# A fused graph layer on one core: gate products in fp32r parts, a six-row degree and bias product, and router logits from the raw rows

### What is the reference?

```python
xn = _layernorm(x)
msg = jax.nn.relu(edge_in @ W1.T + b1) @ W2.T + b2
agg = jax.ops.segment_sum(msg, row, num_segments=h.shape[0])
gx = agg @ W_ih.T + b_ih
gh = h @ W_hh.T + b_hh
xr, xz, xn = jnp.split(gx, 3, axis=-1)
hr, hz, hn = jnp.split(gh, 3, axis=-1)
r = jax.nn.sigmoid(xr + hr)
z = jax.nn.sigmoid(xz + hz)
n = jnp.tanh(xn + r * hn)
h_new = (1.0 - z) * n + z * h
...
x = x + gnn(xn) + mix(xn)          # x1 below
h = _layernorm(x)
logits = h @ gate_w + gate_b
probs = jax.nn.softmax(logits, axis=-1)
idx = jnp.argmax(probs, axis=-1)
...                                # capacity 977 rows an expert, two products, gate
x = x + y
```

### Which lines change?

In `gru` the transposed sums and the gate weights are each split into an fp32r high part and an fp32r remainder, and each whole product becomes three fp32r products (high x high, high x low, low x high). ScalarE's evacuation writes the high part, and a new VectorE operation, `low_part`, subtracts it from the bank to give the low part; TensorE's waits on the evacuation become waits on `low_part`. Degree and bias become one fp32r product with six used rows of 64 (high and low parts of either), for which ScalarE copies 64 prepared columns behind a tile's sums. The parts are prepared once, by VectorE, before the first tile. In `routing` TensorE transposes x1 itself, and mean, scale and bias are put on afterwards, on the logits of all tiles at once, with the column sums of the gate weights; there are four buffers, the logits of four tiles share a bank, and the loops are unrolled.

```diff
-        sums = sb("sums", [P, 2, SW])
-        sT = sb("sT", [P, 2, 2, P])
-        degT = sb("degT", [2, 2, P])
+        R = 64
+        sums = sb("sums", [P, 2, H + R])
+        sT = sb("sT_high", [P, 2, 2, P], F32R)
+        sT_low = sb("sT_low", [P, 2, 2, P], F32R)
+        wg_high, wg_low = sb("wg_high", [P, 2, H3], F32R), sb("wg_low", [P, 2, H3], F32R)
+        low_ok, wg_ok = sem("sT_low_made"), sem("wg_split")
+        degree = sb("degree", [P, NT])
+        d_high = sb("d_high", [P, NT], F32R)
+        parts = sb("parts", [P, NT, R])
+        degT = sb("degT", [R, 2, P], F32R)
+        bias_in = sb("bias_in", [R, H3])
+        bias_tmp = sb("bias_tmp", [R, H3], F32R)
+        bias = sb("bias", [R, H3], F32R)
+        b_in, b_ok, deg_ok = sem("bias_in"), sem("bias_made"), sem("degree_parts_made")
...
+                    sp.dma_start(bias_in[at:at + 1, :], s.bg[row:row + 1, :]).then_inc(b_in, 16)
...
                 def transposes(t, j):
                     pe.wait_ge(s_cp, t + 1)
-                    pe.wait_ge(s_ok, t + 1)
+                    pe.wait_ge(low_ok, t + 1)
                     for c in range(2):
                         nc.tensor.transpose(s.bank[j][:, c * P:(c + 1) * P], sums[:, j, c * P:(c + 1) * P], s.ident[:, :])
-                    nc.tensor.transpose(s.bank[j][0:1, 2 * P:3 * P], sums[:, j, H:SW], s.ident[:, :]).then_inc(s_tr, 1)
+                    nc.tensor.transpose(s.bank[j][0:R, 2 * P:3 * P], sums[:, j, H:H + R],
+                                        s.ident[:, :]).then_inc(s_tr, 1)
 
                 def products(t, j):
-                    pe.wait_ge(s_ok, t + 3)
+                    pe.wait_ge(low_ok, t + 3)
                     pe.wait_ge(c_in, t + 1)
                     for bank, lo, hi, signal in ((2 + j, 0, 512, rz_mm), (4 + j, 512, H3, n_mm)):
                         for c in range(2):
-                            nc.tensor.matmul(s.bank[bank][:, 0:hi - lo], sT[:, j, c, :], s.wg[:, c, lo:hi],
-                                             start=c == 0, stop=False)
-                        nc.tensor.matmul(s.bank[bank][:, 0:hi - lo], degT[:, j, :], s.bg[:, lo:hi],
+                            into = s.bank[bank][:, 0:hi - lo]
+                            nc.tensor.matmul(into, sT[:, j, c, :], wg_high[:, c, lo:hi], start=c == 0, stop=False)
+                            nc.tensor.matmul(into, sT[:, j, c, :], wg_low[:, c, lo:hi], start=False, stop=False)
+                            nc.tensor.matmul(into, sT_low[:, j, c, :], wg_high[:, c, lo:hi], start=False, stop=False)
+                        nc.tensor.matmul(s.bank[bank][:, 0:hi - lo], degT[:, j, :], bias[:, lo:hi],
                                          start=False, stop=True).then_inc(signal, 1)
 
+                pe.wait_ge(b_ok, 2)
+                pe.wait_ge(wg_ok, 2)
...
                 def copy_sums(t, j):
                     act.wait_ge(s_tr, t + 1)
-                    nc.scalar.copy(sums[:, j, :], s.big_s[:, ds(t * SW, SW)]).then_inc(s_cp, 1)
+                    nc.scalar.copy(sums[:, j, 0:H], s.big_s[:, ds(t * SW, H)])
+                    nc.scalar.copy(sums[:, j, H:H + R], parts[:, ds(t, 1), :].rearrange("p a r -> p (a r)")).then_inc(s_cp, 1)
 
                 def evacuate(t, j):
                     act.wait_ge(s_tr, t + 3)
                     act.wait_ge(n_mm, t + 1)
-                    nc.scalar.copy(degT[0:1, j, :], s.bank[j][0:1, 2 * P:3 * P])
+                    nc.scalar.copy(degT[:, j, :], s.bank[j][0:R, 2 * P:3 * P])
                     nc.scalar.copy(sT[:, j, :, :], s.bank[j][:, 0:H].rearrange("p (c n) -> p c n", c=2)).then_inc(s_ok, 1)
...
+                v.sem_inc(low_ok, 2)
+                v.tensor_copy(wg_high[:, :, :], s.wg[:, :, :]).then_inc(wg_ok, 1)
+                v.wait_ge(wg_ok, 1)
+                v.tensor_tensor(wg_low[:, :, :], s.wg[:, :, :], wg_high[:, :, :].bitcast(F32), ALU.subtract).then_inc(wg_ok, 1)
                 v.sem_inc(c_in, 2)
-                v.memset(degT[:, :, :], 1.0).then_inc(deg_one, 1)
+                ch.then(v.memset(parts[:, :, :], 0.0))
+                v.memset(parts[:, :, 2:3], 1.0)
+                v.memset(parts[:, :, 34:35], 1.0)
+                ch.mark(v.memset(bias_tmp[:, :].bitcast(F32), 0.0))
+                ch.mark(v.tensor_copy(degree[:, :], s.big_s[:, :].rearrange("p (t f) -> p t f", f=SW)[:, :, H:SW].rearrange("p t f -> p (t f)")))
+                ch.all_but(0)
+                ch.mark(v.tensor_copy(bias[:, :], bias_tmp[:, :].bitcast(F32)))
+                ch.then(v.tensor_copy(d_high[:, :], degree[:, :]))
+                for at in (0, 32):
+                    v.tensor_copy(parts[:, :, at:at + 1].rearrange("p t r -> p (t r)"), d_high[:, :].bitcast(F32))
+                    last = v.tensor_tensor(parts[:, :, at + 1:at + 2].rearrange("p t r -> p (t r)"), degree[:, :],
+                                           d_high[:, :].bitcast(F32), ALU.subtract)
+                last.then_inc(deg_ok, 1)
+                v.wait_ge(b_in, 96)
+                v.tensor_copy(bias[0:3, :], bias_in[0:3, :])
+                v.tensor_copy(bias_tmp[32:35, :], bias_in[32:35, :]).then_inc(b_ok, 1)
+                v.wait_ge(b_ok, 1)
+                v.tensor_tensor(bias[32:35, :], bias_in[32:35, :], bias_tmp[32:35, :].bitcast(F32), ALU.subtract).then_inc(b_ok, 1)
                 base = ch.n
+
+                def low_part(t, j):
+                    v.wait_ge(s_ok, t + 3)
+                    v.tensor_tensor(sT_low[:, j, :, :], s.bank[j][:, 0:H].rearrange("p (c n) -> p c n", c=2),
+                                    sT[:, j, :, :].bitcast(F32), ALU.subtract).then_inc(low_ok, 1)
...
+                low_part(0, 0)
+                low_part(1, 1)
                 gate_sums(0, 0, 0)
                 candidate(0, 0)
+                low_part(2, 0)
                 gate_sums(1, 1, 0)
                 update(0, 0, 0)
                 candidate(1, 1)
-                with v.Fori(1, NT // 2) as i:
+                with v.Fori(1, NT // 2 - 1) as i:
+                    low_part(2 * i + 1, 1)
                     gate_sums(2 * i, 0, i)
                     update(2 * i - 1, 1, i - 1)
                     candidate(2 * i, 0)
+                    low_part(2 * i + 2, 0)
                     gate_sums(2 * i + 1, 1, i)
                     update(2 * i, 0, i)
                     candidate(2 * i + 1, 1)
...
-        xl = sb("xl", [P, 2, H])
-        xlT = sb("xlT", [P, 2, 2, P])
+        D = 4
+        xT = sb("xT_raw", [P, D, 2, P])
+        colsum = sb("colsum", [P, NX])
...
-                pe.sem_inc(xl_tr, 2)
-                pe.sem_inc(lg_mm, 2)
-
-                def transposes(t, j):
-                    pe.wait_ge(xl_ok, t + 1)
-                    pe.wait_ge(xlT_ok, t + 1)
+                for c in range(2):
+                    last = nc.tensor.matmul(s.bank[6][:, 0:NX], s.ones[:, :], s.gatew[:, c, :], start=c == 0, stop=c == 1)
+                last.then_inc(col_mm, 1)
+
+                def transposes(t):
+                    if t >= D:
+                        pe.wait_ge(xT_ok, t - D + 1)
                     for c in range(2):
-                        last = nc.tensor.transpose(s.bank[j][:, c * P:(c + 1) * P], xl[:, j, c * P:(c + 1) * P], s.ident[:, :])
-                    last.then_inc(xl_tr, 1)
-
-                def logits(t, j):
-                    pe.wait_ge(xlT_ok, t + 3)
-                    pe.wait_ge(lg_ok, t + 1)
+                        last = nc.tensor.transpose(s.bank[t % D][:, c * P:(c + 1) * P],
+                                                   s.x1_all[:, t * H + c * P:t * H + (c + 1) * P], s.ident[:, :])
+                    last.then_inc(x_tr, 1)
+
+                def logits(t):
+                    g, m = t // D, t % D
+                    pe.wait_ge(xT_ok, t + 1)
+                    if m == 0 and g >= 2:
+                        pe.wait_ge(lg_ok, g - 1)
                     for c in range(2):
-                        last = nc.tensor.matmul(s.bank[2 + j][:, 0:NX], xlT[:, j, c, :], s.gatew[:, c, :],
+                        last = nc.tensor.matmul(s.bank[4 + g % 2][:, m * NX:(m + 1) * NX], xT[:, t % D, c, :], s.gatew[:, c, :],
                                                 start=c == 0, stop=c == 1)
                     last.then_inc(lg_mm, 1)
 
-                transposes(0, 0)
-                with pe.Fori(0, NT // 2 - 1) as i:
-                    for j in range(2):
-                        transposes(2 * i + j + 1, 1 - j)
-                        logits(2 * i + j, j)
-                transposes(NT - 1, 1)
-                logits(NT - 2, 0)
-                logits(NT - 1, 1)
+                for t in range(NT + 2):
+                    if t < NT:
+                        transposes(t)
+                    if t >= 2:
+                        logits(t - 2)
...
-                act.sem_inc(xlT_ok, 2)
-                with act.Fori(0, NT // 2) as i:
-                    for j in range(2):
-                        t = 2 * i + j
```

(62 more changed lines are left out.)

### Where does the old version spend its time?

The page is one execution under the profiler, slowest core; times in us unless marked ns, Lnnn a source line. Parts: engine busy times, 40 slices in busy tenths (PEclk is TensorE's granted clock), DMA queues, the critical chain, the costliest instruction groups (busy, mean ns, idle before and its releaser), DMA issues. The chain is left out here.

```text
span 3389.0 us, 57184 instructions
## 1 busy us (share of the span) xinstructions
PE 2378.7 (70%) x12745; PEld 1778.3 (52%) x12746; DVE 2027.3 (60%) x4856; ACT 1197.6 (35%) x2703; POOL 1942.0 (57%) x1922
## 2 busy tenths in 40 slices
PE   2000188788545545999999999999899852888880
PEld 1000044444334335888888888888544542777760
DVE  8855766666513445666666666666466643465653
ACT  1000022222233432444444444444366412555540
POOL 1388677777777776777777777777300015222216
PEclk7555599999755667999999999999899856999995
DMA  5322255656444553555555555555644502222215
GB/s 194 111 60 61 70 185 187 189 188 190 147 119 144 171 162 109 161 155 155 161 157 159 155 161 155 162 154 160 101 132 133 174 20 94 74 83 67 82 34 154
DMA packets 438545, 451.76 MB, mean 133 GB/s; under 512 B 153193, under 2 KB 375199, under 8 KB 437297
## 3 DMA queue, kind: packets, MB, share of 16 engines
q1 hardware_dynamic: 361335, 255.29, 25.2%
q0 software_dynamic: 77136, 195.69, 19.7%
HBM read 309.72 MB, written 152.03 MB: 136 GB/s over the span
## 5 line engine op out<-in xcount | busy, mean ns | idle before, releaser
L523 POOL DMA_INDIRECT sorted_d<-ea,slot_i x830 | 870.0, 1048 | 276.8 <-issue 237.3
L1055 POOL DMA_INDIRECT qg<-q_tab,eb x880 | 844.6, 960 | 287.3 <-issue 224.6
L1187 DVE TENSOR_TENSOR big_s<-big_s,bank 128x257 f32 x880 | 369.3, 420 | 262.1 <-PE bank L1094 247.0
L1139 ACT ACTIVATE r_full<-hq 128x512 f32<-128x512 f32 x440 | 277.9, 631 | 605.2 <-DVE hq L1180 605.2
L1094 PE MATMUL bank<-r_full,onehots 128*128 128x257 f32 x1760 | 457.3, 382 | 3.3 <-ACT r_full L1139 3.3
L1084 PE MATMUL bank<-big_p,ohT 128*128 x1760 | 347.3, 279 | 0.0
L1081 PE MATMUL bank<-w1c_high,eaT 128*128 128x256 f32 x880 | 322.0, 366 | 0.4 <-DVE hq L1180 0.4
L1094 PEld LDWEIGHTS bank<-r_full,onehots 128*128 128x128 f32 x1760 | 302.3, 192 | 32.8 <-ACT r_full L1139 4.1
L1180 DVE TENSOR_TENSOR hq<-bank,qg 128x512 f32<-128x512 f32 x440 | 301.5, 685 | 16.4 <-DMA qg<-q_tab,eb 10.2
L1071 PE MATMUL bank<-ident_r,onehots 128*128 128x128 f32 x880 | 247.3, 345 | 80.7 <-DVE onehots L1172 78.0
L511 DVE CAST ea<-ea 128x640 fp32r<-128x640 f32 x83 | 42.0, 506 | 402.8 <-DMA ea<-in_edge_attr 383.6
(11 more groups left out here) (293 smaller groups left out, 5289.8 us busy)
## 6 DMA issues: line engine op xcount, KB each, us to landing
eb<-sorted_d SPq DMA_DIRECT2D x110, 520.0 KB, 4.5
ea<-in_edge_attr SPq DMA_DIRECT2D x83, 320.0 KB, 3.6
gh_d<-gh SPq DMA_DIRECT2D x50, 384.0 KB
ght<-gh_d SPq DMA_DIRECT2D x50, 384.0 KB, 3.1
incoming<-in_L_ffn_w SPq DMA_DIRECT2D x16, 1024.0 KB, 5.2
qg<-q_tab,eb POOLq DMA_INDIRECT x880
sorted_d<-ea,slot_i POOLq DMA_INDIRECT x830
xt<-x_pad SPq DMA_DIRECT2D x102, 128.0 KB
```

The lines of the kernel that those rows point to most:

```text
L523: g.indirect_dma_start(out=s.sorted_d, out_offset=OFF(ap=slot_i[:, h, j:j + 1], axis=0), in_=ea[:, h, j, :], in_offset=None).then_inc(scat ...
L1055: g.indirect_dma_start(out=qg[:, q, j, :], out_offset=None, in_=s.q_tab, in_offset=OFF(ap=eb[:, c, n % LOAD, j, AT_DST:AT_ROW].bitcast(I32 ...
L1139: nc.scalar.activation(r_full[:, n % 4, :, 0:H], hq[:, n % 4, :, :], ACT.Relu).then_inc(r_ok, 1)
L1187: v.tensor_tensor(rows, rows, s.bank[S_BANKS[n % 2][j]][:, 0:SW], ALU.add).then_inc(s_ok, 1)
```

### What were the times without the change?

| what | value |
|---|---|
| median of three runs | 3387.1 us |
| the profiled execution: own time, span | 3390.86 us, 3389.0 us |
| share of the span busy: PE, DVE, ACT, POOL | 70%, 60%, 35%, 57% |
| mean granted TensorE clock | 0.84 |
| gated update: first and last own instruction | 2427.59 to 2682.67 us |
| two tiles of the gated update, steady | 9.87 us (candidate at 2655.85, again at 2665.72) |
| 2500 to 2560 us: PE, DVE, ACT busy, clock | 60.00, 40.87, 37.64 us, 1.00 |
| routing: its first instruction, first transpose | 2682.95, 2687.72 us |
| two tiles of the logits, steady | 2.81 us (ACT copy at 2747.01, again at 2749.82) |
| 2680 to 2740 us: PE, DVE, ACT busy, clock | 46.96, 25.59, 15.97 us, 0.50 |

### What was predicted before the run?

The prediction took TensorE to bound the gated update before, and a ring between VectorE and ScalarE after: 3387 + 38 (ring) + 6 (clock) + 12 (setup) - 20 (routing) = 3423 us, 8 times in 10 within 3395 to 3445.

### Did it help?

Slower: a run takes 0.79% more time than it did.

The changed kernel takes 3414.1 us (median of four runs, 3409.62 to 3416.84) against 3387.7 us for the kernel before: ratio 1.0079, 95% interval 1.0061 to 1.0096, so 27 us or 0.8% slower. The profiled execution took 3409.62 us and is the fastest of the four; its span is 3407.9 us.

What follows compares the result with a forecast made beforehand.

Steps and rivals of the forecast that it cites:

- TensorE bounds the gated update before, and its gain is lost: Gated update: TensorE busy 60.00 of 60 us before; its work falls to roughly 3 us a tile, without gain.
- The ring costs 38 us: Gated update: VectorE and ScalarE wait for each other in turn, 11.4 us for two tiles against 9.87, +38 us.
- 6 us for TensorE's lower clock: Gated update: half-idle TensorE may fall to the lower clock, its work near 6 us a tile, +6 us.
- 12 us of setup on VectorE: Before the first tile: VectorE splits weights, clears 128x3200, prepares degree and bias with nothing beside it, about +12 us.
- -16 us for routing: Routing: 0.24 us a tile saved, -12 us; TensorE starts some 5 us earlier; 1 us for scale and bias.
- -4 more as a weighed chance of the higher clock: Routing: unbroken TensorE work might bring the higher clock, making about -43 us there; weighed in as 4 us more.
- the earlier start: Routing: TensorE starts some 5 us earlier, counted within the -16 us.
- The way to the other side: Gated update: VectorE's own 3.8 us a tile bounds it, -55 us there, total near 3330 us; faster by over 0.2%: 0.11.

### Why was the prediction right, and which terms were mis-sized?

The main cause of the loss: the new VectorE operation that makes the low part closed a ring between VectorE and ScalarE, and the ring is longer than the TensorE work that it was meant to shorten. In VectorE's queue the low part of tile t+1 stands ahead of the gate sums of t; it waits for ScalarE's evacuation of t+1, which stands behind the tanh of t-1, which waits for VectorE's candidate of t-1. Two tiles took 11.30 us instead of 9.87, and the whole gated update 39.1 us more. With the low part moved behind the gate sums, and nothing else changed, the kernel took 3390.8 us, a ratio of 0.9999 to the kernel before where the change as made stood at 1.0079. With ScalarE's evacuation moved ahead of the tanh instead, which cuts this ring, the ratio was 0.9961.

Point by point:

- **TensorE bounds the gated update before, and its gain is lost.** Right. It was busy for 60.00 of 60 us before and for 222 of 279 us after, and the loop got slower. Its work, put at roughly 3 us a tile at full clock, was 3.6 (in the kernel with the low part moved, 7.16 us busy in two tiles at a clock of 1.00), which changed nothing here.
- **The ring costs 38 us** (11.4 us a pair against 9.87, over 25 pairs). The mechanism was right, and the pair was 11.30 us: the low part delayed the gate sums by 0.34 us a tile where 0.4 was put, 2.5 us over 25 pairs. Between the candidates of tiles 0 and 46, which are 23 pairs, it cost 31.1 us. The two pairs that this leaves out were counted with 3 us, and the last of them, from tile 46 on, lost only 0.5 (9.81 us against 9.35); and the first tiles of the kernel before were 1.5 us slower than its steady pace (228.56 us where 23 pairs of 9.87 make 227.0).
- **6 us for TensorE's lower clock.** Wrong for the change as made. The clock did fall, to a mean of 0.81, and a tile at the lower one took TensorE 6.2 us, as estimated; but the tiles that followed ran at full clock again, and the pair stayed at 11.3 us whether its clock was 0.72 or 1.00. With 8 of 14 products left out the clock was 0.50 throughout, two tiles took 11.29 us, and the kernel 3413.5 us. The clock costs time only where the ring is shorter. With the low part behind the gate sums, the pairs with a clock of 0.70 took 11.16 to 11.20 us instead of 10.10, and all pairs that waited for TensorE cost 5 us; with the evacuation ahead of the tanh they cost 10 us.
- **12 us of setup on VectorE.** The first transpose came 9.7 us later; splitting the weights and clearing the degree columns are 5.5 of them (0.96, 1.76 and 2.73 us).
- **-16 us for routing, and -4 more as a weighed chance of the higher clock.** The new routing alone gave -12 us. The pace was right, 1.17 us a tile. The mis-sized term is the earlier start, put at 5 us. TensorE's first transpose did start 1.2 instead of 5.0 us after the last update, but the first evacuation stands in ScalarE's queue behind the square root of the variances, which waits for VectorE's statistics. So the first tile's logits began 4.2 us after the last update (2723.08) instead of 6.3 us (2689.01), and the start was worth 2.1 us. Scale and bias at the end took 1.2 us, near the 1 us forecast. ScalarE's rows in the kernel after:

```profile
2722.52 0.25 ACT L1549 ACTIVATE rstd<-var 128x50 f32<-128x50 f32 x1 [2.12 <-DVE tmp L1562]
2722.67 0.90 ACT L1554 COPY xT_raw<-bank 128x256 f32<-128x256 f32 x3
```

- **The higher clock in the logits** did not come: 0.50, with TensorE busy for 58.44 of 60 us. It was in the sum with 4 us.

The sum forecast +36 us and +27 was measured: the gated update 56 forecast against 39 measured, routing -20 against -12. The two misses, 17 us and 8 us, had opposite signs, so that the total came out closer than its parts is luck.

The way to the other side, a kernel bound by VectorE's own work at 3330 us, doesn't hold for the change as made. Even with the evacuation ahead of the tanh, the kernel took 3376.85 us: one tile of two did run at VectorE's own 3.94 us where its products came in time, but the other took 5.26 us, as VectorE waited for the sigmoid behind two table loads of 1.28 us. They come once for each turn of the loop, which holds two tiles: the first ScalarE function of the loop's body loads a table, the sigmoid the next, and the second tile loads none. The Trainium skill, "ScalarE activation tables: per-element evaluation and per-set limits", section "Table sets in the compiler and the runtime", says that the back end places the loads per block; the two loads a turn in this trace agree.

In that kernel the average pair was 9.65 us where 9.3 were expected. Its trace shows TensorE's clock in the difference: nine of 23 pairs took 9.2 us, and in the other fourteen, up to 10.01 us, VectorE waited 0.45 to 0.83 us for TensorE's products, which ran at the lower clock in all of them but the first, at the start of the stage. What stays open is how much of this another order of TensorE's work would save, as no run changed that order or held the clock.

### What carries over to other kernels?

A helper operation, such as one that makes a low part, costs more than its own time when it is put at the head of an in-order queue: follow what it waits for through the other engine's queue, and see whether that ends at the operation just before it on its own engine. Here a move of one operation, with no change of work, was worth 27 us: VectorE's low part moved from ahead of the gate sums to behind them. Price the ring by the rows that its members have already, table loads among them, before counting the bounding engine's gain. When a ring is shortened, look at the clock again: what cost nothing behind the long ring of the change as made cost 5 to 10 us behind the shorter ones. And a start that comes earlier is worth only as much as the next engine's queue lets through: look for what stands ahead of the first evacuation.

### What did the runs show of the hardware?

- Unbroken TensorE work did not bring the full clock in the logits. Transposes of 128x128 and fp32 products of 8 columns, 58.44 of 60 us busy, ran at 0.50 (1.2 GHz) throughout. With the new routing alone the stage ahead had ended at 1.00; TensorE then stood idle for 4.99 us, in which the clock fell to 0.50, and it did not rise again in the logits. In the gated update before, with products of 512 and 256 columns and TensorE busy for 60.00 of 60 us, it was 1.00. Whether the logits would keep the full clock without the idle time ahead of them, no run shows.
- With three fp32r products a mean clock of 0.81 was granted in the gated update, with TensorE busy for 222 of 279 us; with one, 0.50, with 132 of 200 us. Neither moved the time.
- An fp32r product of 512 columns started 0.23 us behind the one ahead of it at a clock of 1.00 and 0.43 us at 0.50.
- In the gated update a table load took 1.28 us, started 0.01 us after the operation ahead of it and was followed by its function 0.02 us later, so it cost 1.3 us in all. The Trainium skill, "ScalarE: Activation LUTs", section "What ACT_TABLE_LOAD costs", gives the same 1283 ns and adds a drain of about 1380 ns for every switch; no such time shows in this loop, and the measurement decides here.
